# Two classes of late slots, six batches read back and added between the last slots, and a reordered plan in a fused convolution, attention, Gram and expert kernel

### What does this kernel compute?

```python
x = x + _L0_conv_ref(_gn(x), ...)      # local correlation and 1x1 convolution
x = x + _L1_conv_ref(_gn(x), ...)      # attention, softmax over the batch
x = x + _L2_conv_ref(_gn(x), ...)      # Gram matrix of each batch
x = x + _L3_conv_ref(_gn(x), ...)      # experts
...
probs = jax.nn.softmax(logits.astype(jnp.float32), axis=-1)
rw, sel = jax.lax.top_k(probs, TOP_K)                  # TOP_K = 2
rw = rw / jnp.sum(rw, axis=-1, keepdims=True)
combine = jnp.sum(jax.nn.one_hot(sel, E, dtype=x.dtype) * rw[..., None], axis=1)
for e in range(E):                                     # E = 8, C = 256
    h = jax.nn.gelu(x @ w1[e].T, approximate=False) * (x @ w3[e].T)
    out = out + combine[:, e:e + 1] * (h @ w2[e].T)
```

### What does the change do?

The late slots get two classes of tokens: those of the first six batches (1,536 tokens) and the rest, which fill the places that the first class leaves free in its slots. All pairs of the first six batches then lie in the first 31 slots. Their two planes are read back when 31 slots have landed, and the sums, turns and residual adds of five to six batches are put into the steps of the slots 37 to 41; the other batches follow after the last slot. The plan of the late slots gets more operations on VectorE; operations of the gates move into the links of the ranks; the stores of rows and gates, two gathers and a scatter, and the start of the last normalisation change places. The turned gated rows move to other PSUM banks, and the last eight slots leave the loop.

```diff
+    SPLIT = 12
+    FIRST_SLOTS = (TOP * SPLIT * P + E * (P - 1)) // P
+    FIRST_BATCHES = SPLIT * P // N
+    DONE_BATCHES = 5
...
+        sums_at = {37: (0,), 38: (1, 2), 39: (3,), 40: (4,), 41: (5,)}
...
+        def batches_at(s):
+
+            return sums_at.get(s, ()) if isinstance(s, int) else ()
...
+            store_rows(0)
+            store_gates(0)
+            store_rows(1)
+            store_rows(2)
+            store_rows(3)
+            store_gates(1)
+            for i in range(YR):
+                sp.wait_ge(y_out[i], 16 * ((FIRST_SLOTS - i + YR - 1) // YR))
+            for b in range(FIRST_BATCHES):
+                for top in range(TOP):
+                    sp.dma_start(y_back[top][:, H * b:H * (b + 1)], y_dram[top * T + b * N:top * T + (b + 1) * N].rearrange("(p t) c -> p t c", p=P)
+                                 ).then_inc(y_in[b], 16)
+            for b in range(DONE_BATCHES):
+                store_out(b)
+            for i in range(YR):
+                sp.wait_ge(y_out[i], 16 * ((SLOTS - i + YR - 1) // YR))
+            for b in range(FIRST_BATCHES, B):
+                sp.dma_start(y_back[0][:, H * b:H * (b + 1)], y_dram[b * N:(b + 1) * N].rearrange("(p t) c -> p t c", p=P)
+                             ).then_inc(y_in[b], 16)
+            for b in range(DONE_BATCHES, B):
+                store_out(b)
...
-            for k in range(3):
-                scatter(k)
+            scatter(0)
+            scatter(1)
             pool.wait_ge(plan_done, 3)
             pool.wait_ge(row_out[1], 16 * 3)
             pool.wait_ge(zero_out, 16)
-            for k in range(EARLY, EARLY + 3):
-                gather(k)
+            gather(EARLY)
+            gather(EARLY + 1)
+            scatter(2)
+            gather(EARLY + 2)
...
-                nc.scalar.activation(gated_t[:, r % 2], ps[:, 4 + r % 2, 0:C], ACT.Copy).then_inc(gt_done, 1)
+                nc.scalar.activation(gated_t[:, r % 2], ps[:, 2 + r % 2, C:2 * C], ACT.Copy).then_inc(gt_done, 1)
...
             turned_rows(0, 0)
+            deviation(3, 2, 2)
             turned_rows(1, 1)
-            deviation(3, 2, 2)
...
-            for b in range(B):
+            for b in range(FIRST_BATCHES, B):
...
+            def late_rank(step):
+
+                half, n = 1, TOP * HALF
+                every, first = (s_view(COUNTS + i * E, [1, E]) for i in range(2))
+                own_mask = s_view(4 * TILES * E + HALF * E, [TILES * E, TOP], [E, HALF], [1, E])
+                low, high = (s_view(BACK + i * E, [1, E]) for i in range(2))
+                of_own = s_view(SPLIT_AT, [HALF, TOP], [1, HALF])
+                if step == 0:
+                    nc.vector.tensor_scalar(s_view(COUNTS, [1, 2 * E]), view(ps, RANKS[half] + HALF * E, [[1, 2 * E]]), 1.0 / P,
+                                            (P - 1) / (2.0 * P), ALU.mult, ALU.add).then_inc(ranks_read, 1)
+                    nc.vector.tensor_tensor(by_expert(9, half), by_expert(4, half), view(ps, RANKS[half], [[0, TOP], [1, HALF * E]]),
+                                            ALU.mult).then_inc(ranks_read, 1)
+                    dve.wait_ge(ranks_read, 2 * half + 2)
+                if step == 1:
+                    link(nc.vector.tensor_scalar(s_view(COUNTS, [1, 2 * E]), s_view(COUNTS, [1, 2 * E]), ROUND, None, ALU.add),
+                         nc.vector.tensor_reduce(pairs(POS, half), s_view(9 * TILES * E + half * HALF * E, [TILES * E, TOP], [E, HALF], [1, E]),
+                                                 AX, ALU.add),
+                         gates(half, 0))
+                if step == 2:
+                    link(nc.vector.tensor_scalar(begin(0, 0, 0, E), first, ROUND, None, ALU.subtract),
+                         nc.vector.tensor_tensor(begin(0, 0, E, E), every, first, ALU.subtract),
+                         nc.vector.tensor_scalar(pairs(HI, half), pairs(POS, half), 1.0 / P, -(P - 1) / (2.0 * P), ALU.mult, ALU.add),
+                         gates(half, 1))
+                if step == 3:
+                    link(begin_sum(0),
+                         nc.vector.tensor_tensor(s_view(SPLIT_OWN, [HALF * E, TOP], [E, HALF], [1, E]), own_mask,
+                                                 s_view(BEGIN + E, [0, TOP], [0, HALF], [1, E]), ALU.mult),
+                         nc.vector.tensor_scalar(pairs(HI, half), pairs(HI, half), ROUND, None, ALU.add))
+                if step == 4:
+                    link(begin_sum(1),
+                         nc.vector.tensor_reduce(s_view(SPLIT_AT, [1, n]), s_view(SPLIT_OWN, [E, n], [1, E]), AX, ALU.add),
+                         nc.vector.tensor_scalar(pairs(HI, half), pairs(HI, half), ROUND, None, ALU.subtract))
+                if step == 5:
+                    link(begin_sum(2),
+                         nc.vector.scalar_tensor_tensor(out=low, in0=first, scalar=-ROUND, in1=s_view(TAKEN, [1, E]), op0=ALU.add, op1=ALU.add),
+                         nc.vector.tensor_scalar(high, every, -ROUND, float(EARLY), ALU.add, ALU.add),
+                         nc.vector.tensor_tensor(s_view(WHICH, [HALF, TOP], [1, HALF]), pairs(HI, half), of_own, ALU.is_ge))
+                if step == 6:
+                    link(begin_sum(3),
+                         nc.vector.scalar_tensor_tensor(out=pairs(LO, half), in0=pairs(HI, half), scalar=-float(P), in1=pairs(POS, half),
+                                                        op0=ALU.mult, op1=ALU.add),
+                         gates(half, 2))
+                if step == 7:
+                    link(nc.vector.tensor_tensor(s_view(SHIFT, [1, 2 * E]), begin(0, 0), s_view(BACK, [1, 2 * E]), ALU.subtract),
+                         nc.vector.tensor_tensor(s_view(BOUND, [1, E]), begin(0, 0, 0, E), s_view(TAKEN, [1, E]), ALU.subtract),
+                         nc.vector.tensor_scalar(s_view(BOUND + E, [1, E]), begin(0, 0, E, E), float(EARLY), None, ALU.subtract))
+                if step == 8:
+                    link(nc.vector.tensor_tensor(s_view(ALL_OWN, [E, PAIRS], [1, E]), s_view(4 * TILES * E, [E, PAIRS], [1, E]),
+                                                 s_view(SHIFT, [0, PAIRS], [1, E]), ALU.mult),
+                         nc.vector.tensor_tensor(s_view(ALL_OWN + PAIRS * E, [HALF * E, TOP], [E, HALF], [1, E]), own_mask,
+                                                 s_view(SHIFT + E, [0, TOP], [0, HALF], [1, E]), ALU.mult))
+                if step == 9:
+                    link(nc.vector.tensor_reduce(s_view(OWN_SHIFT, [1, PAIRS + n]), s_view(ALL_OWN, [E, PAIRS + n], [1, E]), AX, ALU.add))
...
-            for step in range(6):
-                own_rank(1, step)
-                if step < 4:
-                    link(gates(1, step))
-            gates(1, 4)
-            link(nc.vector.tensor_tensor(s_view(BASE, [E, 2], [1, E]), starts(1, 1, [1, 2], [1, E]), s_view(TAKEN, [0, 2], [1, E]),
-                                         ALU.subtract))
-            link(nc.vector.tensor_tensor(s_view(9 * TILES * E, [E, PAIRS], [1, E]), s_view(4 * TILES * E, [E, PAIRS], [1, E]),
-                                         s_view(BASE, [0, PAIRS], [1, E]), ALU.mult))
-            pos, hi = (s_view(o, [1, PAIRS]) for o in (POS, HI))
-            link(nc.vector.tensor_reduce(pos, s_view(9 * TILES * E, [E, PAIRS], [1, E]), AX, ALU.add))
-            gated_half(3, 3)
-            link(nc.vector.tensor_tensor(hi, hi, pos, ALU.add))
-            for q in range(4):
+            for step in range(10):
+                late_rank(step)
+            own_shift, which = s_view(OWN_SHIFT + PAIRS, [1, TOP * HALF]), s_view(WHICH, [1, TOP * HALF])
+            link(nc.vector.tensor_tensor(own_shift, own_shift, s_view(OWN_SHIFT + HALF, [TILES, TOP], [1, HALF]), ALU.subtract),
+                 nc.vector.tensor_tensor(s_view(HI, [1, PAIRS]), s_view(HI, [1, PAIRS]), s_view(OWN_SHIFT, [1, PAIRS]), ALU.add))
+
+            def hot_slots(q):
+
                 js = quarter(q)
                 nc.vector.tensor_tensor(hot_hi[:, 2, js], view(tab, KNUM, [[0, HALF], [1, LATE]]),
                                         s_view(HI + js.start, [1, HALF], [0, LATE]), ALU.is_equal).then_inc(hi_hot, 1)
+
+            count(nc.vector.tensor_tensor(which, which, own_shift, ALU.mult))
+            gated_half(3, 3)
+            hot_slots(0)
+            dve.wait_ge(dve_chain, chain[0])
+            count(nc.vector.tensor_tensor(pairs(HI, 1), pairs(HI, 1), s_view(WHICH, [HALF, TOP], [1, HALF]), ALU.add))
+            hot_slots(1)
+            dve.wait_ge(dve_chain, chain[0])
+            hot_slots(2)
+            hot_slots(3)
             place_in_slot(1, 0)
+            link(gates(1, 3))
+            gates(1, 4)
             gated_half(4, 4)
             place_in_slot(1, 1)
             late_experts, late_own = s_view(EXPERT + EARLY, [1, LATE]), s_view(OWN + EARLY * E, [E, LATE], [1, E])
```

(150 more changed lines are left out.)

### Where does the old version spend its time?

One profiled execution on the slowest core, in us unless ns is written; L12 is line 12 of the kernel. 1 busy time (PEld: TensorE's weight loads), 2 busy tenths in 40 slices (PEclk: granted clock), 3 DMA queues, 4 the chain that ended last, 5 costly groups with the idle time before them and its releaser, 6 DMA issues.

```text
span 624.5 us, 13037 instructions
## 1 busy us (share of the span) xinstructions
PE 566.7 (91%) x4590; PEld 355.8 (57%) x4591; DVE 479.6 (77%) x856; ACT 324.2 (52%) x701; POOL 387.7 (62%) x243
## 2 busy tenths in 40 slices
PE   3998799999999999999999999898998999999955
PEld 1653457655555555555555555477965656666633
DVE  5657767799999999999999999776585843333326
ACT  2633674467676766767677676343324533333310
POOL 2200374699999999999999999333004477666430
PEclk9998796699999999999999999999998999999985
DMA  7130266222333233233234300000113233222129
GB/s 216 46 95 1 82 188 257 89 90 70 102 104 87 88 107 99 72 109 102 75 101 106 92 25 3 1 0 1 35 36 84 74 103 107 93 85 88 66 91 354
DMA packets 34270, 56.60 MB, mean 91 GB/s; under 512 B 8525, under 2 KB 21478, under 8 KB 34086
## 3 DMA queue, kind: packets, MB, share of 16 engines
q1 hardware_dynamic: 28886, 43.16, 23.1%
q0 software_dynamic: 3744, 10.39, 5.3%
q10 hardware_dynamic: 1584, 2.29, 1.0%
HBM read 38.43 MB, written 17.40 MB: 89 GB/s over the span
## 4 chain that ended last, share of the span: by engine, by line
PE 34%; DVE 29%; issue 26%; DMA 6%; ACT 2%; POOL 1%; ACTq 0%; SPq 0%; POOLq 0%; DVEq 0%
DVE m_bf L909 14%; PE ps L1614 11%; PE ps L1638 5%; DVE x_hat L916 5%; PE ps L1414 2%; DVE stats L755 2%; DMA x_hat<-pair_rows 1%; PE ps L1603 1%; PE ps L1627 1%; DMA k_stack<-qk_parts 1%; PE ps L1550 1%; PE ps L1423 1%; PE ps L1498 1%; PE ps L1569 1%; PE ps L1338 1%
## 5 line engine op out<-in xcount | busy, mean ns | idle before, releaser
L401 POOL TENSOR_TENSOR e_ring<-e_ring,x_hat 128x1024 f32<-128x1024 f32 (+1 forms) x127 | 269.7, 2127 | 34.6 <-ACT x_hat L584 22.9
L574 ACT ACTIVATE e_ring<-ps 128x1024 f32<-128x1024 f32 x128 | 131.2, 1025 | 93.5 <-PE ps L1423 93.5
L909 DVE TENSOR_REDUCE m_bf<-ps 128x128 bf16<-128x1024 f32 x128 | 155.5, 1215 | 6.1 <-PE ps L1414 6.1
L916 DVE TENSOR_REDUCE x_hat<-e_ring 128x128 f32<-128x1024 f32 x128 | 154.9, 1210 | 4.5 <-ACT e_ring L574 4.5
L1414 PE MATMUL ps<-q_stack,k_stack 72*128 72x128 bf16 x1024 | 140.4, 321 | 0.8 <-DMA k_stack<-qk_parts 0.8
L1414 PEld LDWEIGHTS ps<-q_stack,k_stack 72*128 72x128 bf16 x1024 | 104.8, 133 | 28.3 <-issue 26.4
L1423 PE MATMUL ps<-m_bf,ident_neg 128*128 128x512 bf16 x256 | 81.6, 402 | 13.7 <-DVE m_bf L909 6.2
L1442 PE MATMUL ps<-e_ring,v_slot 128*32 128x128 f32 x2048 | 86.4, 286 | 1.1 <-POOL e_ring L401 0.6
L1442 PEld LDWEIGHTS ps<-e_ring,v_slot 128*32 128x32 f32 x2048 | 50.3, 109 | 57.0 <-issue 53.4
L1614 PE MATMUL ps<-w_sb,e_ring 128*128 x156 | 75.4, 607 | 0.8 <-issue 0.5
L419 POOL DMA_INDIRECT e_ring<-token_rows,slot_x x39 | 37.7, 968 | 49.0 <-DMA token_rows<-scratch 37.5
(11 more groups left out here) (190 smaller groups left out, 671.6 us busy)
## 6 DMA issues: line engine op xcount, KB each, us to landing
q_stack<-qk_parts SPq DMA_DIRECT2D x32, 288.0 KB
k_stack<-qk_parts SPq DMA_DIRECT2D x32, 288.0 KB
w_sb<-in_w13T_dram SPq DMA_DIRECT2D x16, 256.0 KB, 7.4
qk_parts<-e_ring SPq DMA_DIRECT2D x8, 384.0 KB, 3.5
qk_parts<-scratch SPq DMA_DIRECT2D x2, 1536.0 KB, 19.6
x_res<-in_x_dram SPq DMA_DIRECT2D x8, 256.0 KB, 4.1
w_sb<-in_w2T_dram SPq DMA_DIRECT2D x8, 256.0 KB, 7.5
token_rows<-work SPq DMA_DIRECT2D x4, 512.0 KB, 3.0
```

The source lines that it names most:

```text
L401: nc.gpsimd.tensor_tensor(ev, ev, view(x_hat, CH + (u % RS) * P, [[0, quads], [1, P], [0, 2]]), ALU.mult).then_inc(norm_done, 1)
L574: nc.scalar.activation(e_ring[:, u % ER, :], score_banks(v), ACT.Exp).then_inc(exp_done, 1)
L909: nc.vector.tensor_reduce(m_bf[:, u % 2], by_position(score_banks(v).rearrange("p a c -> p (a c)")), AXY, ALU.max).then_inc(max_done, 1)
L916: nc.vector.tensor_reduce(s_sum[:, u % 2], by_position(e_ring[:, u % ER, :]), AXY, ALU.add).then_inc(sum_done, 1)
```

### How long did it take before?

| | |
|---|---|
| median of 3 runs (lowest to highest) | 621.59 us (620.25 to 624.29) |
| profiled execution: time, span, mean granted clock of TensorE | 626.37 us, 624.5 us, 0.949 |
| busy over the span: PE, DVE, ACT, POOL | 566.7, 479.6, 324.2, 387.7 us |
| steady slots, from one slot's turn of rows to the next | 3.02 us (541.83 to 544.86), PE without a gap |
| 490 to 500 us: PE and DVE busy | 10.00 and 9.58 us of 10 |
| 470 to 480 us: granted clock | 0.83 |
| 608 to 618 us: DMA, granted clock | 380 GB/s, 0.50 |
| after the slots, one batch: plane sum L1266, four turns L1697, residual add L1272 | 0.69, 1.11, 0.69 us |
| last store issued, end of the span | about 621.5 us, 624.5 us |

### What was predicted before the run?

TensorE was taken to set the time through the slots at 3.02 us each, followed by a read-back chain; 621.6 - 6.8 (end) + 1.5 (middle) - 0.5 (start) = about 615.8 us, range 611 to 620.5.

### What happened to the run time?

New time over old: 0.9896, so faster.

The changed kernel takes 615.67 us (median of 5 runs, 614.53 to 619.12). Its ratio to the kernel before is 0.9896, with a 95% interval of 0.9861 to 0.9930. The profiled execution took 619.12 us, with a span of 617.3 us against 624.5 us.

The account below looks back on a forecast made before the run.

Parts of the forecast that it names:

- The end: After the last slot: six of eight batches leave the read-back chain, 8.5 us, less held-back rows; gains 6.5 to 7 us.
- The 12 us: After the last scatter: 4 MB read back from 605.35 to 617.57 us; two batches should need about 4 us instead.
- the estimate: Steps of slots 39 to 41: VectorE's sums and adds of five batches hold back the last expert rows 1.5 to 2 us.
- The middle: Planning of the late slots: two classes and wider expert lists lengthen VectorE's plan; TensorE loses about 1.5 us.
- the count: VectorE's plan: about 1 us more to the fourth gated product, another 1 to the last placement, 1 for wider expert lists.
- The start: Before the first gather: the gates' store, 3.39 us, issued ahead of the rows frees the gather about 0.5 us earlier.
- The strongest way to the other side: Plan delays early gated rows and late gathers 4 us, early read-back delays last scatters another 4; about 623 us.

### Why was the prediction right?

The forecast was 615.8 us within 611 to 620.5; measured were 615.67 us. The main cause is that six of the eight batches are read back while the last slots still run. With the read-back of all batches put back behind the last slot, and everything else of the change kept, the kernel took 624.62 us, 1.0026 (0.9999 to 1.0053) of the time before, and the stretch from the turn of slot 38 to the end went from 24.45 back to 31.59 us; before the change it was 31.46 us.

**The end, forecast at 6.5 to 7 us, gave 7.0 us.** The forecast let the wait from the landing of the last scatter to the landing of the last read fall from 12 to 4 us and counted 8.5 us for it, half a microsecond more than the difference; it fell from 13.5 to 5.5 us, by 8.0 us. Two misreadings cancelled here, and that was luck. The 12 us end with the seventh batch, at 617.57 us; the eighth lands at 618.8 us. And a quarter of the bytes was taken to need a quarter of the time, which leaves out the time until the first data come: in the kernel before, the sums of the first two batches, which waited for their reads, start 3.8 and 5.1 us after the last scatter has landed, and no batch has been stored by then. So two of the eight batches took 5.1 us there already. The 0.4 us between 5.1 and 5.5 us may be contention with the stores of the first batches, which are under way in the changed kernel; that was not tried. Against the gain, the sums and adds hold back the last slots' rows by 1.2 us (the last scatter is issued 11.08 us after the turn of slot 38 instead of 9.89), less than the 1.5 to 2 us of the estimate. From the last landing to the end of the span it takes 5.2 us instead of 5.7 us, which the forecast took as equal.

**The early read-back, not the place of the sums, makes the gain.** VectorE's sums and adds of eight batches ran for 12.3 us before the change, so that their move between the slots could have been the gain. With the six batches read early but summed after the last slot, the kernel took 616.98 us, 0.9916 (0.9887 to 0.9945) of the time before, and the end took 24.98 us, against 24.45 us with the sums between the slots. VectorE has the time for five batches while the last scatter lands and the last reads come in.

**The middle, forecast at 1.5 us of loss from the longer plan, lost 1.3 us, but the plan makes only half of it.** The plan's length on VectorE came near to the count: 1.1 us more to the fourth gated product, where 1 us was counted, and 1.7 us more to the last placement, where 2 us were. With the old plan put back, the stretch from the turn of slot 4 to that of slot 8 gave back 0.7 of its 1.3 us. The other 0.6 us comes with the move of the gated rows to the PSUM banks of the turned rows and the waits that this needs: put alone into the kernel before, that move lengthened this stretch from 15.6 to 16.2 us. Whether the bank or a wait does it is open. The step that failed is the reading of the diff: the moved banks stood in it, and the forecast gave them no price. That the middle's loss came out near 1.5 us is luck to that extent.

**The same move costs another 1.1 us, which the forecast missed.** From slot 8 to slot 38 the changed kernel takes 91.8 us instead of 90.7 us, with a gap of half a microsecond at each of the two places where the loop over the slots begins a turn. Unrolling the last eight slots alone left it at 90.7 us; the moved banks alone made it 92.1 us, with a gap at each of three turns. The gaps stand ahead of a first weights' matmul for which the profile shows no releaser. That the sequencer has more waits with computed values to prepare at a turn is only argued. It is as open whether the load of the slot's expert number into a register counts, which in the code stands ahead of this matmul in both kernels. The Trainium skill, "Runtime: NRT & Kernel Launch", section "Instruction fetch mechanics", says that a taken branch stalls the fetch of instructions when its target lies outside the two pages that are held. The trace before shows the same loop turning without a gap, and no run here tells whether the longer loop body falls under that rule.

**The start, forecast at 0.5 us, gave it.** From ScalarE's copy of the last early rows to the first gather, the three kernels with the old order of the stores take 5.28 to 5.30 us, and the four in which the last store is that of rows, with the gates stored ahead of it, 4.46 to 4.81 us.

Summed, the stretches give -7.0 + 1.3 + 1.1 - 0.5 = -5.1 us; the medians differ by 5.9 us, and the interval of the ratio allows 4.4 to 8.6 us. The forecast landed so close because a missed loss of 1.1 us stood against medians that came out a little better than the stretches. The strongest way to the other side, with the plan and the first gathers held back by 4 us and the last scatters by another 4 us, did not come: the first late gather still landed in time for its slot, the slots' steps stayed at 3.02 us while the 3 MB began to come in, and the last scatter was held back by 1.2 us.

### What carries over to other kernels?

When work ends in a round trip through memory, order the work so that most of its results are final early, and read them back while the engine that sets the time is still busy; here it took six of eight batches out of a read-back of 13.5 us, and left 5.5 us of it. Before paying for a tight interleaving of what follows, look whether the freed engine has idle time at the end anyway: the interleaved sums were worth about 0.5 us, and the bank move that makes room for them costs 1.7 us. Summing after the last slot and leaving the banks as they were should then be about 1.2 us faster than the change; that is an estimate from these two numbers, and no run tried it. When you estimate what is left of a read-back, take the time until its first data apart from the time per batch. And give a price to every buffer that changes its place on the busiest engine, with the waits that the move needs.

### What did the runs show of the hardware that was not expected?

A loop over eight slots on TensorE turns without a visible cost in one kernel (steps of 3.02 us throughout) and with 0.3 to 0.6 us per turn in another one that differs in a buffer's PSUM banks and the waits for them alone; which property decides is open. The last scatter lands 2.4 to 2.9 us after it is issued in all the kernels of which the chain is shown (2.42, 2.63, 2.41 and 2.92 us), although it moves only 128 KB. The Trainium skill, "DMA: Bandwidth & Descriptors", section "Anatomy of one DMA — SWDGE (gpsimd) path", gives a fixed cost of about 2.0 us for a transfer; with the bytes at its rate that is an estimate of 2.3 us, and the traces agree, a little above it.
